# Edge stage of a graph network: who issues the edge attribute loads, and after what

## The chip, the cores and the metric

The kernel runs on one core of a Trainium2 chip. The metric is the time of one execution on the device, in microseconds, as the median over runs. A profile of one execution is used beside it. Its times count from the first instruction, and the engines are PE (TensorE matmuls; PEld is its weight load), DVE (VectorE), ACT (ScalarE), POOL (GpSimd) and SP (SyncE, which here only issues DMAs). A "q" behind an engine's name marks work of its sequencer, such as the issue of a DMA.

## The reference, cut to what matters

The whole computation is two layers of a graph network and a mixture of experts each. The change touches the first graph network only, in the part that makes one message per edge and sums the messages by destination node:

```python
# x: 1250 nodes x 512; 20000 edges, sorted by dst; edge_attr: 20000 x 64
edge_feat = concatenate([x[src], x[dst], edge_attr], axis=-1)
h = mish(edge_feat @ W1 + b1)              # W1: 1088 x 512
messages = mish(h @ W2 + b2)               # W2: 512 x 512
agg = segment_sum(messages, dst, num_segments=1250)
# then: u = mish(concatenate([x, agg]) @ W3 + b3), out = u @ W4 + b4, layer norm, ...
```

## The kernel before, in words

The kernel is a sequence of stages. The one in question is `edge_messages`. The stage ahead of it has multiplied every node by the two 512-row parts of W1 and stored both products to DRAM (`ends_rows`), so that an edge needs two gathered rows, added, instead of two matrix products.

The 20000 edges are taken in 40 groups (`NG`) of 500 (`GE`), each group as 4 tiles (`GT`) of 125 edges (`P`). All engines run the same software pipeline, in which step g works on several groups at once. Each engine has its own program; they meet only at semaphores. In step g:

- POOL (from line 458 on) copies the 8 columns of indices of group g (L463, L464), then issues 8 indirect DMAs, four for the sources and four for the destinations (L471), into buffer u = g mod 2 of `at_src` (a view of `keep.xn`; the profile calls it xn) and `at_dst`. Ahead of the gathers it waits on `s_A` until PE has finished part A of group g-2, the last reader of that buffer. Then it waits for the attributes of group g (`s_attr`) and splits them into a high and a low part: a cast (L476) and a subtraction (L478). Both count up `s_split`. There are two attribute buffers as well.
- PE does part A of group g (L546 to L551: transposes of the gathered sums, and the product with the attribute rows of W1), then the first of four tiles of part B of group g-1 (L534, the product with W2, whose factors are split into a high and a low half each, so that 3 matmuls stand for one per 128 rows), then the sums by destination of group g-3 (L527), then the other three tiles of part B. The sums are made once per block of 125 nodes that the group reaches; a pass over one block is called a visit, it is 8 matmuls in the trace, and most groups need one visit, some two.
- DVE adds the two gathered rows of group g+1 (L572, which waits for the gathers of that group), makes the one-hot matrix of each visit (L577) and adds each visit's sums to `agg` (L580), takes part B out of PSUM (L592), and does the multiplications of the two mish functions (L600, L604) and the low half of the hidden values (L608).
- ACT does the sigmoid, arctan and sine passes of both mish functions (L492 to L508) and, last in the step, the high half of the hidden values (L512). At the head of step g, behind the last activation of step g-1 in ACT's program, it waits on `s_split` for the split of group g-1 and issues two DMAs (L409, in the helper `attributes`), which load the attributes of group g+1 into the buffer that group g-1 had.
- SP waits on `s_A` until part A of group g-1 is done and issues two DMAs (L434, in `fill`) that write zeros into a part of two DRAM tensors of a later stage. They have no reader in this stage.

The semaphore counts are 4 of `s_A` and 2 of `s_split` per group.

Of the kernel before, what the change touches and what calls it, by code (L numbers as in the profile page):

```python
# [35 lines left out]
KC = D // 128  # L36
# [8 lines left out]
def after(eng, sem, value):  # L45

    if isinstance(value, int) and value <= 0:
        return
    eng.wait_ge(sem, value)


def at(t, width):

    return bass.ds(t * width, width)
# [6 lines left out]
class Core:  # L61
# [11 lines left out]
    def sem(self, name):  # L73

        return self.nc.alloc_semaphore(name=name)
# [253 lines left out]
def edge_messages(nc, core, a, keep):  # L329
# [5 lines left out]
    with ExitStack() as ctx:  # L335
# [28 lines left out]
        s_A, s_sigA, s_atanA, s_cosA, s_hid = (sem(n) for n in ("A", "sigmoidA", "arctanA", "cosA", "hidden"))  # L364
        s_B, s_preB, s_sigB, s_atanB, s_cosB, s_msg = (sem(n) for n in ("B", "preB", "sigmoidB", "arctanB", "cosB", "message"))
        s_high, s_low = sem("hidden_high"), sem("hidden_low")
        s_w_attr, s_split, s_rest, s_raw = sem("w_attr"), sem("attr_split"), sem("rest"), sem("bias_raw")
# [4 lines left out]
        def steps(eng, step):  # L372

            for g in range(4):
                step(g, g % 2, g // 2)
            with eng.Fori(2, NG // 2 - 1) as i:
                for u in range(2):
                    step(2 * i + u, u, i)
            for g in range(NG - 2, NG + 3):
                step(g, g % 2, g // 2)  # L380
# [11 lines left out]
        def in_a(g):  # L392
            return not isinstance(g, int) or g < NG
# [4 lines left out]
        def in_c(g):  # L398
            return not isinstance(g, int) or 2 <= g < NG + 2
# [4 lines left out]
        def more(g):  # L404
            return not isinstance(g, int) or g + 1 < NG

        def attributes(eng, g, u):
            for h in range(2):
                eng.dma_start(attr[h * EDGE_DIM:(h + 1) * EDGE_DIM, u, :], a["attr_T"][:, at(g, GE)]).then_inc(s_attr[u], 16)  # L409

        @block.sync
        def _(sp):
            sp.sem_inc(s_hot, BEFORE)
            sp.sem_inc(s_sum, BEFORE)
            sp.sem_inc(s_added, BEFORE)
            for h in range(2):
                sp.dma_start(w_attr_raw[h * EDGE_DIM:(h + 1) * EDGE_DIM, :], a["L0_gnn_W1"][2 * D:2 * D + EDGE_DIM, :]).then_inc(w_in, 16)
            attributes(sp, 0, 0)
            sp.wait_ge(s_raw, 1)
            sp.dma_start(w_bias_raw[0:EDGE_DIM, :], a["L0_gnn_W1"][2 * D:2 * D + EDGE_DIM, :]).then_inc(w_in, 16)  # L420
            for row in (BIAS_HIGH, BIAS_LOW):
                sp.dma_start(w_bias_raw[row, :], a["L0_gnn_b1"].rearrange("(a n) -> a n", a=1)).then_inc(w_in, 16)
            sp.dma_start(w2_raw, a["L0_gnn_W2"].rearrange("(k p) n -> p k n", p=128)).then_inc(w_in, 16)
            sp.dma_start(b2_rows[:, :], a["L0_gnn_b2"].rearrange("(a n) -> a n", a=1).broadcast_to([P, D])).then_inc(w_in, 16)

            def step(g, u, half):
                if in_a(g):
                    after(sp, s_A, KC * g)
                    fill(g)

            def fill(g):

                for rows, first, n in ((keep.slots_dram, 0, ROW_FILL), (keep.results_dram, FIRST_FILL, RESULT_FILL)):
                    sp.dma_start(rows[bass.ds(g * n + first, n), :], no_rows[0:n, :]).then_inc(s_filled, 16)  # L434

            sp.wait_ge(s_none, 1)
            steps(sp, step)
            sp.wait_ge(s_filled, 16 * 2 * NG)
# [44 lines left out]
        @block.scalar  # L483
        def _(act):
            def step(g, u, half):
                if more(g):
                    after(act, s_split, 2 * g)
                    attributes(act, g + 1, 1 - u)
                if in_c(g):
                    act.wait_ge(s_preB, GT * (g - 1))  # L490
                    after(act, s_msg, g - 2)
                    act.activation(th2[:, :, :], pre2[:, u, :, :], ACT.Sigmoid, scale=-1.0).then_inc(s_sigB, 1)  # L492
                if in_a(g):
                    act.wait_ge(s_A, KC * g + KC)
                    after(act, s_hid, g)
                    act.activation(th1[:, :, :], pA[:, :, 0:GE], ACT.Sigmoid, scale=-1.0).then_inc(s_sigA, 1)
                if in_a(g):
                    act.wait_ge(s_sigA, g + 1)
                    act.activation(th1[:, :, :], th1[:, :, :], ACT.Arctan).then_inc(s_atanA, 1)
                if in_c(g):  # L500
                    act.wait_ge(s_sigB, g - 1)
                    act.activation(th2[:, :, :], th2[:, :, :], ACT.Arctan).then_inc(s_atanB, 1)
                if in_a(g):
                    act.wait_ge(s_atanA, g + 1)
                    act.activation(th1[:, :, :], th1[:, :, :], ACT.Sin, scale=-2.0, bias=half_pi[:, :]).then_inc(s_cosA, 1)
                if in_c(g):
                    act.wait_ge(s_atanB, g - 1)
                    act.activation(th2[:, :, :], th2[:, :, :], ACT.Sin, scale=-2.0, bias=half_pi[0:P, :]).then_inc(s_cosB, 1)  # L508
                if in_a(g):
                    act.wait_ge(s_hid, g + 1)  # L510
                    after(act, s_B, GT * (g - 1))
                    act.activation(hid[:, u, 0, :, :], whole[:, :, :], ACT.Copy).then_inc(s_high, 1)  # L512

            act.wait_ge(s_pi, 1)
            act.wait_ge(w_in, 112)
            act.activation(w_attr[:, :], w_attr_raw[:, :], ACT.Copy).then_inc(s_w_attr, 1)
            act.activation(w_bias[:, :], w_bias_raw[:, :], ACT.Copy).then_inc(s_w_attr, 1)
            act.activation(w2[:, 0, :, :], w2_raw, ACT.Copy).then_inc(s_w_attr, 1)
            steps(act, step)

        @block.tensor
# [1692 lines left out]
```

## Time and profile before

| | us |
|---|---|
| median of 3 runs | 4059.93 |
| lowest and highest run | 4055.67, 4068.2 |
| the profiled execution's own time | 4057.72 |
| its span, first to last instruction | 4056.1 |
| PE busy in the span | 3232.6 (80%) |
| DVE busy | 1983.8 (49%) |
| ACT busy | 1290.9 (32%) |
| POOL busy | 1064.4 (26%) |

The edge stage begins at about 195 us and its last visit ends at about 1158 us. A row of the timeline gives the start, the duration, the engine, the line, the operation, what it writes and reads, and in brackets how long the engine had been idle before it and who ended that idle time. A row of the list of waits gives who waited for whom, the total in us, how often, and the longest. Matmuls overlap, so their durations don't add up to time.

### The profile page before, as it was taken

The numbers are of one execution on the slowest core, as the hardware profiler recorded it, in microseconds if no ns is written. First come the engines' busy times: TensorE is split into PE (matmuls) and PEld (weight loads), VectorE is DVE, ScalarE is ACT, GpSimd is POOL, SyncE is SP. The second block draws the span as 40 slices with busy tenths as digits, with TensorE's granted clock in tenths as the row PEclk, the third lists the DMA queues.
The fourth block names the chain that finished last, engine by engine and source line by source line (L and its number), as shares of the span: only waits on it lengthen the run. The fifth ranks groups of instructions, "written<-read, shape, count | busy, mean of one in ns | idle before, by whom it ended". The sixth has DMA issues, their size and how long they took to land. (4 is left out here: it accounts for less than half of the span.)

```text
span 4056.1 us, 52733 instructions
## 1 busy us (share of the span) xinstructions
PE 3232.6 (80%) x16620; PEld 2375.6 (59%) x16621; DVE 1983.8 (49%) x3656; ACT 1290.9 (32%) x1583; POOL 1064.4 (26%) x965
## 2 busy tenths in 40 slices
PE   5658988988889665720999988999889988999753
PEld 2246666666668333410678766886678856787422
DVE  2146666565567253554446533664346534455412
ACT  1157676766611221212123211332113311232210
POOL 0087666666300223431100011001110011000122
PEclk9879999999998877865999999999999999999867
DMA  3254444343210014333000100001000010000035
GB/s 89 85 148 117 122 115 116 113 118 109 73 70 7 28 37 133 118 100 133 2 32 25 56 26 10 28 25 49 26 19 29 15 51 24 32 25 32 21 104 157
DMA packets 169314, 265.45 MB, mean 65 GB/s; under 512 B 71590, under 2 KB 85192, under 8 KB 169205
## 3 DMA queue, kind: packets, MB, share of 16 engines
q1 hardware_dynamic: 60307, 135.15, 9.7%
q0 software_dynamic: 90880, 106.08, 9.1%
q10 hardware_dynamic: 18018, 22.83, 2.1%
q8 instruction: 61, 1.00, 0.1%
q14 instruction: 48, 0.39, 0.0%
HBM read 209.58 MB, written 53.99 MB: 65 GB/s over the span
## 5 line engine op out<-in xcount | busy, mean ns | idle before, releaser
L534 PE MATMUL p_B<-w,hid 128*125 128x512 f32 x1920 | 480.6, 406 | 11.4 <-DVE self_in L592 11.4
L534 PEld LDWEIGHTS p_B<-w,hid 128*125 128x125 f32 x1920 | 358.4, 187 | 121.3 <-issue 18.6
L1762 ACT ACTIVATE b_area<-b_area,b_neg 125x1250 f32<-125x1250 f32 x160 | 214.1, 1338 | 662.2 <-DVE b_neg L2056 662.2
L1917 PE MATMUL b_bank<-self_in,b_probT 125*125 125x128 f32 x3200 | 376.2, 273 | 2.4 <-DVE b_area L2089 2.4
L1917 PEld LDWEIGHTS b_bank<-self_in,b_probT 125*125 125x125 f32 x3200 | 364.9, 188 | 20.5 <-issue 20.5
L2053 DVE CUSTOM_DVE_ANT_0 b_area<-b_bank,b_area 125x1250 f32<-125x1250 f32 x160 | 233.6, 1460 | 244.8 <-PE b_bank L1886 194.2
L1886 PE MATMUL b_bank<-b_KT,b_q_parts 128*125 128x512 f32 (+1 forms) x1440 | 320.8, 368 | 32.4 <-DVE b_top L2053 28.1
L527 PE MATMUL p_sums<-self_in,hot_dst 125*125 125x512 f32 x392 | 210.8, 687 | 96.6 <-DVE hot_dst L577 96.6
L1700 POOL TENSOR_TENSOR b_q_parts<-agg,b_q_parts 128x500 fp32r<-128x500 f32 x40 | 46.3, 1159 | 902.8 <-ACT b_q_parts L1757 902.8
L1841 PE MATMUL b_bank<-b_zT,b_area 128*128 128x250 f32 x1280 | 278.7, 378 | 4.9 <-ACT b_zT L1721 4.9
L1886 PEld LDWEIGHTS b_bank<-b_KT,b_q_parts 128*125 128x125 f32 x1440 | 236.1, 191 | 76.0 <-DVE b_top L2053 30.1
L1841 PEld LDWEIGHTS b_bank<-b_zT,b_area 128*128 128x128 f32 x1280 | 245.8, 192 | 36.3 <-issue 5.8
L1687 POOL TENSOR_TENSOR b_rstd<-b_var,minus_half 125x1 f32<-125x1 f32 x80 | 54.7, 684 | 778.3 <-DVE b_var L90 778.3
L471 POOL DMA_INDIRECT xn<-ends_rows,idx_src x160 | 223.0, 1394 | 79.9 <-issue 79.9
L471 POOL DMA_INDIRECT at_dst<-ends_rows,idx_dst x160 | 226.2, 1414 | 48.7 <-issue 48.7
L527 PEld LDWEIGHTS p_sums<-self_in,hot_dst 125*125 125x125 f32 x392 | 80.6, 216 | 210.7 <-DVE hot_dst L577 120.8
L2070 DVE COPY b_probT<-b_bank 125x500 f32<-125x500 f32 x320 | 202.4, 674 | 1.7
L1902 PE MATMUL b_bank<-ident,b_area 125*125 125x125 f32 x1600 | 201.2, 273 | 0.0
L1902 PEld LDWEIGHTS b_bank<-ident,b_area 125*125 125x125 f32 x1600 | 187.3, 189 | 7.6
L1827 PE MATMUL b_bank<-b_cond_w,b_cond_cur 81*125 81x512 f32 x160 | 61.8, 516 | 158.2 <-DVE b_cond_w L2003 118.3
L546 PE MATMUL p_A<-ident,xn 125*128 125x125 f32 x640 | 97.2, 275 | 62.7 <-DVE xn L572 50.3
L1841 PE MATMUL b_bank<-b_zT,b_m_w 128*128 128x250 f32 x640 | 146.8, 389 | 0.0
(329 smaller groups left out, 5575.5 us busy)
## 6 DMA issues: line engine op xcount, KB each, us to landing
b_area<-log_counts SPq DMA_DIRECT2D x40, 610.4 KB
f_w<-in_L_ffn_w ACTq DMA_DIRECT2D x24, 512.0 KB
f_rows<-expert_rows SPq DMA_DIRECT2D x27, 392.0 KB
expert_results<-f_result SPq DMA_DIRECT2D x27, 392.0 KB
attr<-in_attr_T ACTq DMA_DIRECT2D x78, 125.0 KB, 4.2
expert_rows<-no_rows SPq DMA_DIRECT2D x40, 206.0 KB
b_m_w<-in_L_gnn_m_w SPq DMA_DIRECT2D x8, 1024.0 KB
log_counts<-log_pairs SPq DMA_DIRECT2D x10, 610.4 KB
```

Source lines behind the costliest of these rows:

```text
L471: pool.indirect_dma_start(to[:, u, j, :], None, rows, bass.IndirectOffsetOnAxis(ap=idx[:, u, j:j + 1], axis=0)).then_inc(s_rows[u], 16)
L527: mm = pe.matmul(sums[:, :], hot[:, j, :], pre2[:, u, j, :], start=(j == 0), stop=(j == GT - 1))
L534: mm = pe.matmul(pB[:, j % BANKS, :], hid[:, 1 - u, mine, k, j * P:(j + 1) * P], w2[:, other, k, :], start=(k + mine + other == 0), stop=( ...
L546: pe.matmul(pA[:, f, j * P:(j + 1) * P], at_src[:, u, j, f * 128:(f + 1) * 128], keep.ident[0:P, 0:P], start=(j == 0), stop=False, is_tran ...
L1762: act.activation(prob[:, h % 2, :], prob[:, h % 2, :], ACT.Exp, bias=neg[:, h % 2, :], accum_out=den[:, h % 2, :]).then_inc(s_P, 1)
L1827: mm = pe.matmul(bank[0:P, 2 * u + s, :], cond[:, u, :], cond_w[:, s, :], start=True, stop=True)
L1841: mm = pe.matmul(pair_half[:, half, h * W2P:(h + 1) * W2P], weight[:, k, head * 128:(head + 1) * 128], zT[:, k, :], start=(k == 0), stop=( ...
L1886: mm = pe.matmul(score[:, at0:at0 + n], q_parts[:, u, mine, h, :], KT[:, other, h, at0:at0 + n], start=(mine + other == 0), stop=(mine == 1))
L1902: mm = pe.transpose(turned[:, b, t * P:(t + 1) * P], prob[:, h % 2, (t0 + t) * P:(t0 + t + 1) * P], keep.ident[0:P, 0:P])
L1917: mm = pe.matmul(att_sum[:, h * DH:(h + 1) * DH], probT[:, h % 2, t, :], V[:, t * D + h * DH:t * D + (h + 1) * DH], start=(t == 0), stop=( ...
L2053: dve.tensor_tensor_reduce(prob[:, h % 2, :], score[:, 0:NODES], log_cur[:, u, :], 1.0, -3.0e38, ALU.add, ALU.max, top[:, h % 2, :]).then_ ...
L2070: dve.tensor_copy(probT[:, o, 4 * b:4 * b + 4, :].rearrange("p t m -> p (t m)"), turned[:, b, 0:4 * P]).then_inc(s_e[b], 1)
```

## The change

Both waits at the head of SP's and ACT's step are changed. ACT issues no DMA in its steps any more. SP waits for the split of group g-1, issues the two attribute loads of group g+1 and, directly behind them, the two fills of group g, which no longer wait for part A of group g-1 themselves.

```diff
@@ block.sync: step of SP
             def step(g, u, half):
+                if more(g):
+                    after(sp, s_split, 2 * g)
+                    attributes(sp, g + 1, 1 - u)
                 if in_a(g):
-                    after(sp, s_A, KC * g)
                     fill(g)
@@ block.scalar: step of ACT
             def step(g, u, half):
-                if more(g):
-                    after(act, s_split, 2 * g)
-                    attributes(act, g + 1, 1 - u)
                 if in_c(g):
```

## Rows read from the trace of the kernel before

**Rows 1.** Waits, 309 to 1096 us: waiter, releaser, total us, times, longest.
```profile
POOL attr_high L476 <- DMA attr<-in_attr_T: 128.8, 27, 10.4
DVE xn L572 <- DMA at_dst<-ends_rows,idx_dst: 59.8, 19, 4.7
```

**Rows 2.** Groups by line, 309 to 1096 us: the visits' matmuls.
```profile
L527 PE MATMUL p_sums<-self_in,hot_dst 125*125 125x512 f32 x344 | 185.0, 687 | 81.5 <-DVE hot_dst L577 81.5
```

**Rows 3.** Timeline, POOL, ACT and DVE, 411 to 445 us.
```profile
411.50 1.21 POOL L471 DMA_INDIRECT at_dst<-ends_rows,idx_dst  x1 [0.30 <-issue]
...
415.08 1.88 ACT L512 ACTIVATE hid<-hid_whole 128x2000 fp32r<-128x2000 f32 x1 [5.13 <-DVE hid_whole L600]
415.31 1.14 ACTq L409 DMA_DIRECT2D attr<-in_attr_T  x2
...
418.80 1.70 POOL L476 CAST attr_high<-attr 128x500 fp32r<-128x500 f32 x1 [6.08 <-DMA attr<-in_attr_T]
...
420.55 2.28 DVE L572 TENSOR_TENSOR xn<-xn,at_dst 125x2048 f32<-125x2048 f32 x1
...
425.72 1.24 POOL L471 DMA_INDIRECT xn<-ends_rows,idx_src  x1 [1.05 <-issue]
...
434.56 2.28 DVE L604 TENSOR_TENSOR self_in<-self_in,th 125x2048 f32<-125x2048 f32 x1
434.83 3.09 POOL L471 DMA_INDIRECT xn<-ends_rows,idx_src  x1 [0.30 <-issue]
...
438.23 1.85 POOL L471 DMA_INDIRECT at_dst<-ends_rows,idx_dst  x1 [0.30 <-issue]
...
438.92 0.68 DVE L592 TENSOR_TENSOR self_in<-p_B,b_rows 125x512 f32<-125x512 f32 x1
...
443.42 1.23 POOL L471 DMA_INDIRECT xn<-ends_rows,idx_src  x1 [1.12 <-issue]
444.28 2.29 DVE L572 TENSOR_TENSOR xn<-xn,at_dst 125x2048 f32<-125x2048 f32 x1 [4.68 <-DMA at_dst<-ends_rows,idx_dst]
```

**Rows 4.** Stretches between ends of part A: length, busy by engine, granted clock.
```profile
396.55:421.12 24.57, 20.86 (x82) 14.30 (x80) 13.08 (x11) 16.95 (x11) 15.07 (x14) 0.86 0.41 123
421.12:440.10 18.98, 18.51 (x82) 13.39 (x81) 13.13 (x10) 14.30 (x9) 15.80 (x12) 1.00 0.43 115
```

**Rows 5.** Timeline, PE: first transpose of group 4, and of group 39.
```profile
308.99 0.59 PE L546 MATMUL p_A<-ident,xn 125*128 125x125 f32 x4
...
1095.77 0.59 PE L546 MATMUL p_A<-ident,xn 125*128 125x125 f32 x4
```

**Rows 6.** Timeline, PE and DVE, the two visits of one step.
```profile
847.05 3.70 PE L527 MATMUL p_sums<-self_in,hot_dst 125*125 125x512 f32 x8 [2.23 <-DVE hot_dst L577]
...
852.23 3.70 PE L527 MATMUL p_sums<-self_in,hot_dst 125*125 125x512 f32 x8 [1.48 <-DVE hot_dst L577]
```

**Rows 7.** The attribute loads: issue duration (ns), and their time to landing.
```profile
L409 ACTq DMA_DIRECT2D attr<-in_attr_T x78: 472/555/619, 207.5 to 1065.0; - x78
...
DMA to landing us min/median/max: 2.5/4.1/7.9
```

**Rows 8.** Timeline, SP: the second issue of the first fill.
```profile
200.90 8.10 SPq L434 DMA_DIRECT2D expert_results<-no_rows  x1
```

**Rows 9.** Timeline, 616 to 641 us: index copy behind a busy DVE.
```profile
616.42 2.93 PE L534 MATMUL p_B<-w,hid 128*125 128x512 f32 x12
...
618.48 2.24 POOL L463 COPY idx_src<-src_i 125x4 int32 x1
...
622.43 1.24 POOL L471 DMA_INDIRECT xn<-ends_rows,idx_src  x1 [1.12 <-issue]
...
634.91 1.85 POOL L471 DMA_INDIRECT at_dst<-ends_rows,idx_dst  x1 [0.30 <-issue]
...
640.05 2.29 DVE L572 TENSOR_TENSOR xn<-xn,at_dst 125x2048 f32<-125x2048 f32 x1 [3.78 <-DMA at_dst<-ends_rows,idx_dst]
```

**Rows 10.** The stretch behind the end of part A at 636.75 us.
```profile
636.75:660.20 23.45, 20.18 (x81) 13.95 (x80) 13.11 (x11) 14.28 (x9) 14.24 (x15) 0.93 0.43 128
```

## The prediction

> **What bounds the kernel now.** I read the list of waits first, for the stretch from 309 to 1096 us, which is the edge stage without its first four groups and without its end [rows 1]. Three waits matter and they hang together. POOL waits 128.8 us for the attribute loads, 27 times. DVE waits 59.8 us for gathered rows at the head of its step, 19 times. PE waits 81.5 us for the one-hot matrix that DVE makes behind that [rows 2]. Then the timeline shows the order [rows 3]. In the step of 396.55 to 421.12 us POOL has issued its last gather at 412.71 (411.50 + 1.21). The attributes were only issued by ACT at 415.31, beside its last activation of the step (415.08), so POOL sits idle for 6.08 us and casts at 418.80. Its next gathers begin at 425.72, which is 4.6 us after part A has freed their buffer (421.12). They are issued until 440.08, DVE could take them at 439.60 (438.92 + 0.68) but gets them at 444.28, having waited 4.68 us. So the late load of one step is paid by PE in the next, and the steps alternate: 24.57 us with the wait, 18.98 us without it [rows 4]. PE is the engine that sets the pace: in the short stretch it is busy for 18.51 of 18.98 us. In the long one the granted clock falls to 0.86, against 1.00 in the short one; it fell behind the idle time of PE.
>
> **The most that can be had.** From the first transpose of group 4 to that of group 39 there are 35 steps and 786.8 us (1095.77 - 308.99) [rows 5]. The 344 visit matmuls are 43 visits of 8, so 8 steps have a second visit [rows 2]. A second visit costs 852.23 - 847.05 = 5.18 us [rows 6]. With every step at 18.98 us that would be 35 x 18.98 + 8 x 5.18 = 705.7 us, so 81 us is the most to gain. As a check: of PE's 81.5 us of waiting some 28 us would remain in such steps (0.47 a step, which is 18.98 - 18.51, and 8 x 1.48), so 53 us go, and the rest, 28 us, is what the lower clock costs (20.86 - 18.51 = 2.35 us in the long stretch, about 12 times).
>
> **The change part by part.**
>
> *The two loads leave ACT.* 78 issues of 0.555 us leave ACT's sequencer [rows 7]. They ran beside the 1.88 us activation of L512: 415.31 + 1.14 = 416.45, before 415.08 + 1.88 = 416.96. I price this at nothing. Without that cover it would be at most 1.1 us a step.
>
> *They are issued by SP when the split of group g-1 is done.* That is POOL's split one step earlier, so the load has a whole step of POOL, some 18 us, in place of starting behind ACT's work. A landing takes 4.1 us in the median and 7.9 us at most [rows 7]. POOL's wait of 128.8 us goes entirely. What is late next? In the step at 412.71 POOL can split at once. The way from the last gather to the next first one, without disturbance, is 443.42 - 440.08 = 3.34 us, so POOL is ready at 416.05 and then waits for part A, until 421.12. A wait of 5 us thus takes the place of the one removed, but it ends 4.6 us sooner. The first gather meets L572 of DVE (420.55 to 422.83). A gather that meets such an operation ends about 1.1 us behind it (434.83 + 3.09 = 437.92, and L604 ended at 436.84), so it ends at 423.9; seven more at 1.51 us end at about 434.5, just as L604 begins. That is 5.6 us sooner than 440.08. With the same landing of 4.2 us the rows are there at 438.7, and DVE comes for them at 439.60: the wait of 4.68 us is zero.
>
> *The next step is not as good.* POOL's cast and subtraction now meet L604 and L608, which DVE runs back to back, and then L572; I let the cast end behind L604 (437.3) and the subtraction behind L608 (440.2). The index copies then meet L572, and the next gathers start about 3.7 us after part A. The last of them meets L604 again; issued by +16.8 and landed by +20.6, while DVE comes at +18.5: a wait of 2.1 us. Behind that wait POOL works undisturbed, and the following step has none again. So I expect single-visit steps to alternate between a wait of 0 and of 2.1 us, and a second visit (5.18 us more) to hide it. Of the 27 single-visit steps I let 13 wait: 13 x 2.1 = 27 us. At 2.1 us of idle time the clock stays near 1.00. Gain: 81 - 27 = 54 us.
>
> *The fills go earlier.* They are issued behind the attribute loads instead of at the end of part A. Nothing here reads them. SP's second issue took 8.10 us at the start [rows 8]; even that is hidden by the lead of 18 us. What they share with the gathers are the DMA engines, at a share of 0.41 to 0.43 [rows 4]. The moved transfers now start at the end of POOL's split, when the last gathers may still land. No row shows that coincidence by itself. I bound it by the landings: last gather to DVE's add is 444.28 - 440.08 = 4.2 us in one step and 640.05 - 636.76 (634.91 + 1.85) = 3.3 in another [rows 3, 9], so -0.9 to +0.9 us on a step, which is -12 to +24 us over the steps where it decides (13 or 27 of them). I take 0, since the waited steps already have the fills beside their landing.
>
> *The start of the stage.* The loads of group 1 go out some 7 us sooner, behind the weight loads. POOL did not wait for them. Nothing.
>
> **Two rules weighed.** The gather of 434.83 took 3.09 us where others take 1.21, and it stood across DVE's L604 [rows 3]. The Trainium skill ("SBUF — State Buffer", section "SBUF: two separate sides") says that VectorE and GpSimd share one port pair as an exclusive lock, and whoever is second blocks for the whole instruction of the first. The trace agrees. It speaks against the change, since a POOL that no longer waits does its split while DVE is at its densest; it is the third rival. The second: the skill's "DMA: Bandwidth & Descriptors", section "Issuing engines are not separate DMA queues", says that issuing from another engine saves only the issue time of the sequencer. By that alone the sum would be 0, for the issue is hidden on ACT; this is the second rival. Against it stands that here the load moves in time, by about a step, as worked out above.
>
> **The rivals.**
>
> 1. *PE becomes the bound everywhere.* The collisions cost less than I let them and no step waits: the whole 81 us, profile 3977, median 3979. For it: POOL's step without its attribute wait is (787 - 128.8)/35 = 18.8 us, less than 18.98, and PE's is longer still with the second visits. Against it: the gathers can't start before part A, so POOL's slack can't be stored.
> 2. *The gathers are late anyway.* POOL waits for part A instead of for the attributes and the gathers begin no sooner: 0 us, median 4060. For it: that wait of 5 us does appear. Against it: 425.72 is 4.6 us behind the end of part A, and only the late split put it there. A partial form, in which the moved fills and loads stretch the landings by 0.9 us in 27 steps (24 us), leaves 30 us: 4030.
> 3. *The port takes over and it is slower.* POOL's index copies fall behind L572 in every step. One step shows the price: the copy took 2.24 us from 618.48, the gathers began at 622.43, 6.0 us after the end of part A at 616.42, DVE waited 3.78 us at 640.05 [rows 9], and the stretch was 23.45 us at a clock of 0.93 [rows 10]. Single-visit steps now average (786.8 - 8 x (18.98 + 5.18))/27 = 22.0 us. At 23.45 in all 27 of them the kernel is 40 us slower: 4100. It decides where the wait averages above some 3 us, that is where the gathers start more than 4.5 us after part A in every step and not in every other. Against it: a step with a wait leaves POOL alone with its split, so the next start is early.
>
> That the change doesn't do what it says, because SP is held up, needs a hold of over 18 us, where the one shown was 8.10.
>
> **How the numbers follow.** The profiled execution took 4057.7 us and the median of the runs is 4059.9, 2.2 more; I take the 54 us from the median: 4006. My own case has 0.58, with a range of 3990 to 4024. Rival 1 has 0.20 (3979). The partial form of rival 2 has 0.11 (4030), its full form 0.05 (4060) and rival 3 0.06 (4100 at full, less if it holds in some steps). A measurement of this kernel tells 0.3%, 12 us, from no change. Faster: 0.58 + 0.20 + 0.11 = 0.89; same 0.05; slower 0.06. The range runs from 3979, which rival 1 gives, to 4036, which the partial form with its bounds gives.
>
> **What would show it.** In the waits: POOL for the attribute load near zero from group 5 on, a new wait of POOL's first gather for PE's part A, in about half of the steps, DVE for gathered rows down from 59.8 to about 27 us, and PE for the one-hot matrix from 81.5 to about 55. Steps of 19 to 21 us, none of 24.6 without a second visit; the granted clock of the waiting steps from 0.86 to near 1.00. POOL's subtraction (L478) grows, since it meets DVE more often. I am wrong if the gathers still begin 4 us and more after each part A, or if DVE's operations L604 to L577 grow by as much as the wait shrinks.

## The result, and the profile after

The changed kernel takes 4008.5 us in the median, against 4060.0 before: 51.4 us less, a ratio of 0.987 with a 95% interval of 0.9853 to 0.9887. The forecast was 4006 with a range of 3979 to 4036. Run again on another chip the ratio was 0.9854 (0.9834 to 0.9875). The kernel before varies from chip to chip by a few us, so ratios are compared below, each with the runs of the kernel before on its own chip.

The waits of the changed kernel, over the same 35 steps as [rows 1], read here from 303 to 1047 us (who waited for whom, total us, times, longest). Behind the diff the lines of DVE and PE have moved up by one and those of POOL down by two: L571 was L572, L591 was L592, L473 was L471.

```profile
POOL xn L473 <- PE p_A L550: 63.3, 8, 10.3
...
PEld p_sums L526 <- DVE hot_dst L576: 38.7, 32, 2.5
PE p_B L533 <- DVE self_in L591: 30.0, 23, 2.4
DVE hid_whole L599 <- ACT th L504: 27.8, 21, 2.0
```

POOL's wait for the attributes, 128.8 us before [rows 1], is not in the list any more. In its place POOL waits for part A, 63.3 us, but in 8 steps only. The wait of PE for DVE's take of part B (30.0 us) is new in this size.

The groups by line of the same stretch (count, busy us and mean ns, idle us before and for whom):

```profile
L526 PE MATMUL p_sums<-self_in,hot_dst 125*125 125x512 f32 x344 | 158.8, 605 | 24.0 <-DVE hot_dst L576 24.0
L603 DVE TENSOR_TENSOR self_in<-self_in,th 125x2048 f32<-125x2048 f32 x36 | 91.5, 2541 | 0.0
L607 DVE TENSOR_TENSOR hid<-hid_whole,hid 128x2000 fp32r<-128x2000 f32 x35 | 86.0, 2458 | 0.0
L571 DVE TENSOR_TENSOR xn<-xn,at_dst 125x2048 f32<-125x2048 f32 x35 | 83.9, 2398 | 11.0 <-DMA at_dst<-ends_rows,idx_dst 11.0
L480 POOL TENSOR_TENSOR attr_low<-attr,attr_high 64x500 fp32r<-64x500 f32 x35 | 68.6, 1960 | 3.0
...
L576 DVE TENSOR_TENSOR hot_dst<-node_id,dst_f 125x500 f32 (+1 forms) x43 | 28.8, 671 | 0.4
```

PE's wait for the one-hot matrix has gone from 81.5 [rows 2] to 24.0 us, DVE's for gathered rows from 59.8 [rows 1] to 11.0 us. Two of DVE's operations have become longer, L603 and L607, and one shorter, L576, which makes the one-hot matrix. The same three in the kernel before, with POOL's subtraction, over 309 to 1096 us:

```profile
L478 POOL TENSOR_TENSOR attr_low<-attr,attr_high 64x500 fp32r<-64x500 f32 x35 | 85.4, 2440 | 3.0
...
L604 DVE TENSOR_TENSOR self_in<-self_in,th 125x2048 f32<-125x2048 f32 x36 | 82.2, 2283 | 0.0
L608 DVE TENSOR_TENSOR hid<-hid_whole,hid 128x2000 fp32r<-128x2000 f32 x35 | 78.2, 2235 | 0.0
...
L577 DVE TENSOR_TENSOR hot_dst<-node_id,dst_f 125x500 f32 (+1 forms) x43 | 50.7, 1179 | 0.9 <-issue 0.6
```

So POOL already held DVE up in the kernel before, at another operation. In the step of [rows 3] its subtraction stood behind L572, which ended at 422.83, and L577, ready by then, took 1.75 us:

```profile
420.58 3.38 POOL L478 TENSOR_TENSOR attr_low<-attr,attr_high 64x500 fp32r<-64x500 f32 x1
...
422.75 1.75 DVE L577 TENSOR_TENSOR hot_dst<-node_id,dst_f 125x500 f32 x1
```

The timeline of the changed kernel shows how L607 is held up (start, duration, engine, line, operation, and in brackets the idle time before it):

```profile
388.33 0.62 POOL L478 CAST attr_high<-attr 128x500 fp32r<-128x500 f32 x1
388.80 2.30 DVE L603 TENSOR_TENSOR self_in<-self_in,th 125x2048 f32<-125x2048 f32 x1
389.04 3.19 POOL L480 TENSOR_TENSOR attr_low<-attr,attr_high 64x500 fp32r<-64x500 f32 x1
391.03 3.30 DVE L607 TENSOR_TENSOR hid<-hid_whole,hid 128x2000 fp32r<-128x2000 f32 x1
...
392.40 1.14 SPq L409 DMA_DIRECT2D attr<-in_attr_T  x2
393.74 0.28 SPq L436 DMA_DIRECT2D expert_rows<-no_rows  x1
394.22 1.15 SPq L436 DMA_DIRECT2D expert_results<-no_rows  x1
394.25 0.68 DVE L591 TENSOR_TENSOR self_in<-p_B,b_rows 125x512 f32<-125x512 f32 x1
...
394.85 2.28 DVE L571 TENSOR_TENSOR xn<-xn,at_dst 125x2048 f32<-125x2048 f32 x1
...
395.62 2.62 POOL L473 DMA_INDIRECT xn<-ends_rows,idx_src  x1 [1.12 <-issue]
```

POOL's subtraction starts at 389.04, stands behind L603 until 391.10 and ends at 392.23; L607, ready at 391.03, stands behind the subtraction for 1.1 us and takes 3.30 us where it took 2.23. DVE has no idle time ahead of L571: the gathered rows were there. The stretch as a whole, whose granted clock of 0.99 stands against 0.96 in the kernel before, in the view that cuts the trace into stretches (length, busy us of PE, PEld, DVE, ACT and POOL with their counts, granted clock, DMA share, GB/s):

```profile
309.00:1046.00 737.00, 682.72 (x2863) 483.02 (x2862) 471.16 (x367) 546.78 (x315) 553.30 (x406) 0.99 0.41 119
```

The first transposes of groups 4 and 39 [rows 5] are now here:

```profile
309.18 0.59 PE L545 MATMUL p_A<-ident,xn 125*128 125x125 f32 x4
...
1046.79 0.59 PE L545 MATMUL p_A<-ident,xn 125*128 125x125 f32 x4
```

That is 737.6 us for the 35 steps, where it was 786.8. So 49.2 us of the gain lie in these steps, and 31.9 us are left above the 705.7 us that the prediction took for the floor.

### The profile page after: what moved, and what is told of

Same layout as the page of the kernel before. It is cut to its first block and busy times, and to the rows that moved or that the text cites. A ratio compares the mean times of both kernels' runs of the same rounds, so it can differ in the third digit from the quotient of the medians.

```text
span 4006.8 us, 52733 instructions
## 1 busy us (share of the span) xinstructions
PE 3217.0 (80%) x16620; PEld 2373.0 (59%) x16621; DVE 1980.1 (49%) x3656; ACT 1291.2 (32%) x1583; POOL 1092.2 (27%) x965
## 5 line engine op out<-in xcount | busy, mean ns | idle before, releaser
L1885 PE MATMUL b_bank<-b_KT,b_q_parts 128*125 128x512 f32 (+1 forms) x1440 | 320.9, 368 | 31.9 <-DVE b_top L2052 27.6
L473 POOL DMA_INDIRECT xn<-ends_rows,idx_src x160 | 232.2, 1451 | 134.5 <-issue 71.2
L473 POOL DMA_INDIRECT at_dst<-ends_rows,idx_dst x160 | 213.0, 1331 | 48.8 <-issue 48.8
L526 PE MATMUL p_sums<-self_in,hot_dst 125*125 125x512 f32 x392 | 185.9, 618 | 40.9 <-DVE hot_dst L576 40.9
L1720 ACT ACTIVATE b_zT<-b_bank 128x500 f32<-128x500 f32 x80 | 42.7, 586 | 322.3 <-PE b_bank L1833 321.9
```

Source lines behind the costliest of these rows:

```text
L473: pool.indirect_dma_start(to[:, u, j, :], None, rows, bass.IndirectOffsetOnAxis(ap=idx[:, u, j:j + 1], axis=0)).then_inc(s_rows[u], 16)
L526: mm = pe.matmul(sums[:, :], hot[:, j, :], pre2[:, u, j, :], start=(j == 0), stop=(j == GT - 1))
L1885: mm = pe.matmul(score[:, at0:at0 + n], q_parts[:, u, mine, h, :], KT[:, other, h, at0:at0 + n], start=(mine + other == 0), stop=(mine == 1))
```

## The experiments

Two questions were open. What in the change brings the gain: the engine that issues, the moment of the loads, or the moved fills? And what holds the last 32 us: gathers that start late, or DVE that stands behind POOL?

**The fills alone.** The loads stay with ACT.

```diff
                 if in_a(g):
-                    after(sp, s_A, KC * g)
+                    after(sp, s_split, 2 * g)
                     fill(g)
```

> Only the fills move: SP issues the fills of group g when the split of group g-1 is done; ACT keeps the attribute loads where they were. My theory (the whole gain of 51 us comes from the earlier landing of the attribute loads): no change, 4060, within 6 us, POOL still waits about 129 us for the attributes. Rival (the fills at the end of part A disturbed the gathers, and moving them is part of the gain): 4040 or less.

Measured: 4079.2 us, ratio 1.0041 (1.0027 to 1.0054). Neither was right: the fills alone make it 0.4% slower. They bring no part of the gain. POOL's wait for the attributes rose to 157.8 us and DVE's for gathered rows to 71.4 (both over 309 to 1096 us). From the end of POOL's last gather to DVE's start it took 5.0 to 5.8 us in eleven of the 23 steps from 290 us on in which DVE waited, and 3.3 to 4.4 in the others; before it was 3.3 to 4.4 in all but the first of 20 (4.7). One of the long ones:

```profile
328.00 2.41 POOL L471 DMA_INDIRECT at_dst<-ends_rows,idx_dst  x1 [0.30 <-issue]
...
335.79 3.18 DVE L572 TENSOR_TENSOR xn<-xn,at_dst 125x2048 f32<-125x2048 f32 x1 [3.71 <-DMA at_dst<-ends_rows,idx_dst]
```

335.79 - 330.41 = 5.4 us. Its fills had been issued at 315.78, just ahead of the gathers. That alone doesn't tell the long ones from the short, which had their fills as close ahead (all 1.1 to 3.8 us ahead of the first gather): in the long ones the eight gathers were issued within 13.2 us, in the short ones they took 13.7 us and more. Seven waits of the kernel before had gathers issued within 13.1 us, and there the way was 3.6 to 4.4 us.

**SP issues, but as late as ACT did.**

```diff
                 if in_a(g):
                     after(sp, s_A, KC * g)
                     fill(g)
+                if more(g):
+                    after(sp, s_high, g)
+                    attributes(sp, g + 1, 1 - u)
```

(ACT's two lines are out, as in the change.)

> SP issues the attribute loads of group g+1, but only when ACT has finished its last activation of group g-1, which is when ACT issued them; the fills stay behind part A. My theory (when the loads go out decides, not who issues them): as before, 4060 to 4068, since the loads even go out about 1.5 us later than before (they wait for the end of that activation and not for its start). Rival (taking 78 issues off ACT's sequencer is what helps): near 4009.

Measured: 4074.0 us, ratio 1.0015 (0.9996 to 1.0035). The same as before. POOL's wait for the attributes rose to 172.2 us, since these loads go out a little later still than ACT's did. Who issues is worth nothing that can be told here; the next experiment asks it from the other side.

**ACT issues, but early.**

```diff
                     act.activation(th1[:, :, :], pA[:, :, 0:GE], ACT.Sigmoid, scale=-1.0).then_inc(s_sigA, 1)
+                if not isinstance(g, int) or g + 2 < NG:
+                    act.wait_ge(s_split, 2 * g + 2)
+                    attributes(act, g + 2, u)
```

(SP's loads are out, its fills wait for part A again as they did before, and ACT loads group 1 ahead of its first step.)

> ACT issues the attribute loads of group g+2 in its step g, right behind the sigmoid of part A of group g; the fills stay behind part A. My theory: as good as the change, 4005 to 4015, no wait of POOL for the attributes. Rival (ACT's sequencer was the matter, or the fills were): at most half of the gain, 4035 or more.

Measured: 4010.1 us, ratio 0.9859 (0.9837 to 0.9881), with the fills where they were before. That is the whole gain from the moment of the loads alone, without SP and without moving the fills.

**The end of part A as the trigger.**

```diff
                 if more(g):
-                    after(sp, s_split, 2 * g)
+                    after(sp, s_A, KC * g)
                     attributes(sp, g + 1, 1 - u)
```

> As the change, but SP waits for the end of part A of group g-1 and not for the split of group g-1, for both the loads and the fills; the loads of group g+1 then go out some 2 to 17 us later than in the change, still 15 us ahead of their cast. My theory (any time that is 8 us ahead of the cast is as good): the same as the change within 6 us, 4003 to 4015. Rival (the split as the trigger gives something of its own, or the loads beside the first gathers disturb them): 4020 or more.

Measured: 4018.5 us, ratio 0.9874 (0.985 to 0.9898). The median is above what I expected, the ratio is that of the change within both intervals. On the same chip the kernel with ACT's early loads had 4010.1, and the slowest of its four runs is level with the fastest of these four (4011.1), so this kernel is probably slower by some 8 us than that one. In its trace the last gather reached DVE after 3.8 to 4.6 us in five of seven waits, against 3.3 to 3.6 with ACT's early loads. Whether that is the reason was not tested.

**What is left: the index copies.**

```diff
-                pool.tensor_copy(idx_src[:, u, :], keep.src_i[:, at(g, GT)]).then_inc(s_idx, 1)
-                pool.tensor_copy(idx_dst[:, u, :], keep.dst_i[:, at(g, GT)]).then_inc(s_idx, 1)
```

> On top of the change, what keeps it above the bound of 81 us of gain. This kernel leaves out POOL's two index copies of every step: the indices of groups 0 and 1 are copied once and serve all groups, so the gathered rows are wrong ones, of the same number and size. Theory D (what is left is DVE standing behind POOL's subtraction on the shared port, 1.26 us at a time): copies of 0.18 us hold DVE up for nearly nothing, 4000 to 4010. Rival G (what is left is gathers that start late, because the copies stand behind DVE for up to 4.4 us): 15 us or more below the change, 3993 or less.

Measured: 4005.1 us, ratio 0.9859 (0.984 to 0.9878). No gain that can be told from the change. DVE's wait for gathered rows fell to 0.6 us, and that brought no time. L603 was held up more (2685 ns in the mean) and L607 less (2294 ns), together about as much as in the change.

**What is left: the subtraction.**

```diff
-                pool.tensor_tensor(attr_low[0:EDGE_DIM, u, :], attr[0:EDGE_DIM, u, :], attr_high[0:EDGE_DIM, u, :].bitcast(F32),
-                                   ALU.subtract).then_inc(s_split, 1)
```

> On top of the change. This kernel leaves out POOL's subtraction of every step: the low part of the attributes is zero. Theory D: DVE's L603 and L607 fall back to 2.28 and 2.23 us, PE's wait for DVE's take of part B from 30 to under 10 us, time 3980 to 3993. Rival G: the gathers start up to 3 us sooner, but DVE waited only 11 us for them in 35 steps, so no more than that, 3998 or more.

Measured: 3970.3 us, ratio 0.9767 (0.9749 to 0.9785), 10 us below the range. The groups by line of this kernel, 303 to 1047 us, which is some 37 of its steps:

```profile
L603 DVE TENSOR_TENSOR self_in<-self_in,th 125x2048 f32<-125x2048 f32 x37 | 84.5, 2284 | 0.0
L607 DVE TENSOR_TENSOR hid<-hid_whole,hid 128x2000 fp32r<-128x2000 f32 x37 | 83.8, 2265 | 0.0
...
L571 DVE TENSOR_TENSOR xn<-xn,at_dst 125x2048 f32<-125x2048 f32 x35 | 79.8, 2279 | 0.0
```

All three are back at or near their undisturbed length. Over the 35 steps, here 303 to 1010 us, PE's wait for DVE's take went from 30.0 to 19.3 us only, not to under 10, though. The steps from group 4 to group 39 take 704.5 us (304.36 to 1008.85), the floor of 705.7 as worked out ahead. Leaving out one operation of POOL, 1.26 us long by itself, was enough to reach it.

**The split in the middle of the gathers.** The three lines of the split stand behind the first two gathers of the group.

> On top of the change, nothing left out: POOL does its split of group g behind the first two of the eight gathers of group g and not behind the last, so that it falls where DVE waits for PE's sums. Theory D: DVE is no longer held up, which is worth up to 20 us, and the gathers end 2 us later, of which some 3 us are slack: 3990 to 4005. Rival G: the later gathers cost 2 us in most steps, 4020 or more.

Measured: 4076.1 us, ratio 1.0035 (1.0022 to 1.0048): the gain is gone. DVE's L604 and L608 were undisturbed (2281 and 2233 ns), which is the half of theory D that held; but DVE waited 64.4 us for the gathers, 17 times. The 3 us of slack that I counted on were not there. This kernel's split also sets off SP's loads and fills, which so started amid the gathers. The wait at 429.66 us, from the split on:

```profile
410.83 1.24 POOL L477 TENSOR_TENSOR attr_low<-attr,attr_high 64x500 fp32r<-64x500 f32 x1
412.25 1.14 SPq L409 DMA_DIRECT2D attr<-in_attr_T  x2
...
419.83 1.21 POOL L480 DMA_INDIRECT at_dst<-ends_rows,idx_dst  x1 [0.30 <-issue]
...
429.66 2.82 DVE L572 TENSOR_TENSOR xn<-xn,at_dst 125x2048 f32<-125x2048 f32 x1 [4.50 <-DMA at_dst<-ends_rows,idx_dst]
```

From the last gather's end to DVE it took 8.3 to 8.8 us in 16 of the 17 waits, where the change has 3.3 to 3.8 in five of its six over the same stretch. That is some 5 us more, and none of the waits is longer than 4.8 us. By these rows the late landing, and not the 2 us by which the split moves the gathers, is most of the loss. That is an estimate: this split was not run with SP held back.

**The index copies ahead of the split.**

> On top of the change, nothing left out: POOL copies the indices of group g+1 ahead of the split of group g and not behind it, where DVE is less dense. Theory D: the subtraction still meets DVE, no change within 6 us, 4003 to 4015. Rival G: the gathers of the next group start up to 2 us sooner, 3995 or less.

Measured: 4007.6 us, ratio 0.9863 (0.9847 to 0.988). No change, as theory D has it. DVE waited for gathered rows once, 2.4 us, and its two long operations were held up to 2526 and 2645 ns in the mean instead.

**The changed kernel again.**

> The changed kernel once more, on the same chip as the two that follow. The ratio to before should be 0.987 again; if it is 0.984, the kernel that waited for part A was no slower than the change.

Measured: 4010.7 us, ratio 0.9854. It lies between the two values, so it doesn't settle whether the kernel that waited for part A (0.9874) was slower. (The second half of the expectation has it the wrong way round: 0.984 here would have made that kernel the slower one.)

**The subtraction on DVE, where DVE waits for PE.**

```diff
+            def attr_rest(g, u):
+                dve.wait_ge(s_cast, g + 1)
+                after(dve, s_A, KC * (g - 1))
+                dve.tensor_tensor(attr_low[0:EDGE_DIM, u, :], ..., ALU.subtract).then_inc(s_split, 2)
...
                 take_b(0)
+                if more(g):
+                    attr_rest(g + 1, 1 - u)
                 take_b(1)
```

(POOL only casts and counts up `s_cast`.)

> On top of the change, nothing left out: DVE does the subtraction for group g+1 itself, in step g between its first and second take of part B, where it waits about 1.4 us for PE; POOL only casts. Theory D: the operation of some 0.6 us fits into that idle time and nothing of DVE stands behind POOL's subtraction any more, so all or most of the 38 us that leaving it out gave: 3968 to 3985. Rival (DVE's own work now sets the pace, or the subtraction now stands behind POOL's gathers): 3995 or more.

Measured: 4007.1 us, ratio 0.9852 (0.9833 to 0.987). The same as the change. The time is that of the rival, but neither of its two causes is what the trace shows. The subtraction took 0.66 us in idle time and DVE's long operations came down to 2337 and 2288 ns in the mean, but DVE waited 30.4 us for gathers, in 18 steps. The timeline:

```profile
394.65 0.66 DVE L573 TENSOR_TENSOR attr_low<-attr,attr_high 64x500 fp32r<-64x500 f32 x1
394.75 1.66 POOL L473 DMA_INDIRECT xn<-ends_rows,idx_src  x1 [0.30 <-issue]
...
395.49 1.14 SPq L409 DMA_DIRECT2D attr<-in_attr_T  x2
...
396.82 0.28 SPq L436 DMA_DIRECT2D expert_rows<-no_rows  x1
397.30 1.34 SPq L436 DMA_DIRECT2D expert_results<-no_rows  x1
...
399.74 1.21 POOL L473 DMA_INDIRECT at_dst<-ends_rows,idx_dst  x1 [0.30 <-issue]
...
409.21 2.29 DVE L568 TENSOR_TENSOR xn<-xn,at_dst 125x2048 f32<-125x2048 f32 x1 [2.73 <-DMA at_dst<-ends_rows,idx_dst]
```

The subtraction now comes in the middle of POOL's gathers, and it is what lets SP go. SP's four transfers start at 395.5 to 397.3, amid the gathers, and the last gather, issued by 400.95, reaches DVE at 409.21: 8.3 us, where the change has 3.3 to 3.8 in six of its seven waits from 290 us on.

**The same with the index copies ahead of the cast.**

> As the kernel with DVE's subtraction, and POOL copies the indices of the next group ahead of its cast. Theory D: the copies were worth nothing by themselves and are worth at most 5 us here, since the gathers start earlier than DVE asks for them: within 6 us of the kernel with DVE's subtraction alone. Rival G: 10 us or more below it.

Measured: 4005.6 us, ratio 0.9841 (0.9815 to 0.9867). Within 6 us of the kernel before it, so again the copies are worth nothing that can be told.

**SP goes behind POOL's last gather.** As the kernel with DVE's subtraction, and:

```diff
                 if more(g):
                     after(sp, s_split, 2 * g)
+                    sp.sem_inc(s_gate_sp, 1)
+                    sp.wait_ge(s_cast, g + 1)
+                    sp.sem_inc(s_gate_sp, 1)
                     attributes(sp, g + 1, 1 - u)
```

> As the kernel with DVE's subtraction, nothing left out, but SP waits with the loads and the fills of step g until POOL has cast the attributes of group g, that is until the last gather of group g has been issued (in the kernel before this one, DVE's subtraction in the middle of the gathers set them off, and the last gather reached DVE 5.4 to 8.4 us after its issue, against 3.3 to 4.1 in the change). Theory L (transfers that start amid the gathers stretch their landing, and that ate the gain of the moved subtraction): landings back under 4.5 us, DVE's wait for gathers under 15 us, 3968 to 3985. Rival (DVE's own subtraction costs what POOL's did): 4000 or more with landings back to normal.

Measured: 3969.3 us, ratio 0.9769 (0.9747 to 0.9792). Theory L held in the time and in DVE's wait. The timeline of one step:

```profile
409.86 1.21 POOL L477 DMA_INDIRECT at_dst<-ends_rows,idx_dst  x1 [0.30 <-issue]
411.08 0.62 POOL L482 CAST attr_high<-attr 128x500 fp32r<-128x500 f32 x1
...
411.94 1.14 SPq L410 DMA_DIRECT2D attr<-in_attr_T  x2
413.28 0.27 SPq L440 DMA_DIRECT2D expert_rows<-no_rows  x1
413.75 1.03 SPq L440 DMA_DIRECT2D expert_results<-no_rows  x1
416.79 2.28 DVE L572 TENSOR_TENSOR xn<-xn,at_dst 125x2048 f32<-125x2048 f32 x1
```

DVE comes at 416.79, 5.7 us behind the last gather, and does not wait; from 303 to 1010 us it waits for gathered rows in no step. So the landing itself shows only in the five waits of the first groups: 3.7 to 5.0 us, against 5.1 to 7.6 in the kernel with DVE's subtraction alone. The 35 steps take 704.2 us (298.43 to 1002.66), the floor, with nothing left out of the computation. It beats both kernels: by 2.3% the one before, and its interval lies wholly below that of the change.

## Why the prediction was right, point by point

*What bounds the kernel.* Right, and tested: the late load was paid as a wait of PE one step later. With the loads early and nothing else moved the whole gain was there (0.9859), with the issuing engine changed and nothing else it was not (1.0015).

*The most that can be had.* 81 us above a floor of 705.7 us for the 35 steps. Two kernels reached 704.5 and 704.2 us, so the floor was right to 1.5 us. As whole kernels they are 94 and 93 us faster than the kernel before. A part of what exceeds 82 us lies in the first groups, which I left out: group 4 begins at 304.4 and 298.4 us and not at 309. The forecast that the granted clock comes back was right too (0.99).

*The loads leave ACT: nothing.* Right.

*POOL's wait of 128.8 us goes, a wait for part A takes its place.* Right in kind. It was to come in half of the steps and came in 8.

*The next step is not as good: 13 waits of 2.1 us for gathers, 27 us.* This step failed, and that its size was close is luck. 31.9 us were left, but DVE waited 11.0 us for gathers, in 6 steps, and leaving out the index copies took that to 0.6 us without any gain in time. I had let POOL stand behind DVE at every meeting. The meeting goes both ways: POOL's subtraction held L603 and L607 up by as much as 1.1 us at a time, their means rose by 0.26 and 0.22 us, together some 17 us in 35 steps, and behind them the take of part B came late, and PE with it. That is the row of the wait of PE for that take (30.0 us), which the prediction did not have; 10.7 us of it went with the subtraction. In the kernel before the same meeting cost DVE about 22 us at L577 (1179 ns in the mean against 671, 43 times), directly ahead of PE's wait for the one-hot matrix. The prediction read that wait as the work of late gathers alone. The change took the hold off L577 and put it on L603 and L607, which is one reason, beside the fewer waits for gathers, why PE's wait for the one-hot matrix fell to 24.0 where I said 55. How much each gave was not measured. POOL's subtraction, which I expected to grow, fell from 2440 to 1960 ns. Leaving it out took 33 us from the 35 steps (737.6 to 704.5), more than those 17. I think that the delay was passed on round the loop from DVE's take to ACT and back; the profile shows the waits on that loop (27.8 us of L599 for ACT), but they were there without the subtraction too (33.2 us), and the loop itself was not tested. The Trainium skill ("SBUF — State Buffer", section "SBUF: two separate sides") has it that whoever starts first blocks the other for the whole instruction. The trace agrees, in both directions (3.19 us for the subtraction behind L603, 3.30 us for L607 behind the subtraction); I had used one.

*The fills go earlier: -0.9 to +0.9 us on a landing, taken as 0.* Zero was right for the change, as the run with early loads and unmoved fills shows (0.9859 against 0.987 and 0.9854). The bound was far too narrow. Other starts of the same transfers stretched the landing by some 1.5 us (the fills alone) and by 2 to 5 us (loads and fills amid the gathers). The change is spared because the split, its trigger, stands behind the last gather in POOL's program; the last run, which gives the kernel with DVE's subtraction such a trigger again, shows what that is worth (4007.1 to 3969.3 us). It is not spared in its last fill, which has no wait of its own. The timeline of the changed kernel:

```profile
987.62 1.24 POOL L473 DMA_INDIRECT xn<-ends_rows,idx_src  x1 [1.06 <-issue]
988.41 13.17 SPq L436 DMA_DIRECT2D expert_results<-no_rows  x1
...
998.26 1.21 POOL L473 DMA_INDIRECT at_dst<-ends_rows,idx_dst  x1 [0.30 <-issue]
...
1008.08 2.29 DVE L571 TENSOR_TENSOR xn<-xn,at_dst 125x2048 f32<-125x2048 f32 x1 [1.39 <-DMA at_dst<-ends_rows,idx_dst]
```

Two groups' fills go out together ahead of these gathers, one issue takes 13.17 us, and the last gather takes 8.6 us to reach DVE.

*The rivals.* The first, the full 81 us, did not come, but is what the last kernel reaches. The second fell: the gathers began sooner and the time followed. The third, the port takes over, was real in mechanism, but it held DVE and not the gathers; the 32 us of the 81 that the change did not bring came when the subtraction was left out.

## What to carry to other kernels

When a load is late, ask what its issue stands behind in the program of the engine that issues it, and move it in time; which engine issues it made no difference here. What hangs on the same trigger moves with it: a semaphore that frees a buffer also decides when transfers start, and a start amid POOL's gathers cost as much as the mended operation gave. And an operation of POOL is not free because POOL is idle: look at which of DVE's operations it meets, and at their means, in both directions.

## What the runs showed of the hardware that was not expected

- A POOL operation of 1.26 us and a DVE operation with two operands in SBUF hold each other up: 3.19 us for POOL's subtraction behind L603, then 3.30 us for DVE's L607 behind the subtraction. DVE's L599, which has one operand in PSUM, took 2.23 to 2.25 us all 36 times in the changed kernel.
- A POOL gather's way from the end of its issue to its waiting reader was 3.3 to 4.4 us in the kernel before (19 of 20 waits from 290 us on). It was 5.0 to 5.8 us in eleven of 23 waits where some 276 KB of fills had been issued by SP just ahead of the gathers, and 5.4 to 8.4 us (DVE's subtraction) and 8.3 to 8.8 us (the split in the middle, 16 of 17 waits) where loads and fills of some 530 KB started amid them. The mean DMA share from 303 to 1000 us was only 0.42 with the fills alone moved and 0.44 with DVE's subtraction.
